# From qkv to attention: the last tile rotated first, its rows for quad 0 stored and loaded apart, 16 more maxima before the stage's end

**Trace summary.** The page is one execution under the profiler, slowest core; times in us unless marked ns, Lnnn a source line. Parts: engine busy times, 40 slices in busy tenths (PEclk is TensorE's granted clock), DMA queues, the critical chain, the costliest instruction groups (busy, mean ns, idle before and its releaser), DMA issues. The chain is left out here.

```text
span 700.7 us, 10021 instructions; the slowest of 8 cores (689.9 to 700.7 us)
## 1 busy us (share of the span) xinstructions
PE 591.6 (84%) x3288; PEld 347.6 (50%) x3288; DVE 494.9 (71%) x1210; ACT 277.6 (40%) x611; POOL 239.8 (34%) x362
## 2 busy tenths in 40 slices
PE   2589652999999989979756998999999999897986
PEld 1367432979797878868521232333333333323433
DVE  2289998455555487978777786888788888604884
ACT  1142131313131431212210365676677767794222
POOL 0359860304241415636535131323232332334000
PEclk9799885899999999989955698999999999999998
DMA  7702204200000010135548995552707000000000
GB/s 143 258 1 71 78 2 101 103 1 1 0 1 1 1 60 31 61 120 186 175 117 142 170 237 106 76 85 41 121 1 122 2 1 3 3 1 1 0 1 30
DMA packets 46387, 46.55 MB, mean 66 GB/s; under 512 B 7680, under 2 KB 33152, under 8 KB 46336
## 3 DMA queue, kind: packets, MB, share of 16 engines
q1 hardware_dynamic: 46336, 45.92, 28.7%
HBM read 34.70 MB, written 11.01 MB: 65 GB/s over the span
## 5 line engine op out<-in xcount | busy, mean ns | idle before, releaser
L1427 ACT ACTIVATE c_pt<-psum 128x512 f32<-128x512 f32 (+3 forms) x384 | 163.2, 494 | 101.7 <-PE psum L1547 100.0
L1404 POOL TENSOR_SCALAR_AFFINE_SELECT c_pt<-c_pt 128x128 f32<-128x128 f32 x256 | 72.1, 292 | 185.0 <-ACT c_pt L1427 180.2
L173 DVE CUSTOM_DVE_ANT_0 c_junk<-psum,mixed 128x512 bf16<-128x512 f32 (+3 forms) x240 | 111.0, 484 | 29.6 <-PE psum L164 29.2
L164 PE MATMUL psum<-ks,qs 96*128 96x512 bf16 (+3 forms) x288 | 93.4, 347 | 9.4 <-DVE row_mx L176 3.6
L176 DVE TENSOR_REDUCE row_mx<-psum 128x1 f32<-128x512 f32 x128 | 87.7, 685 | 12.5 <-PE psum L164 11.9
L1547 PE MATMUL psum<-qs,ks 99*128 99x512 bf16 (+3 forms) x288 | 82.6, 333 | 4.5 <-DMA qs<-c_mp 3.8
L1562 PE MATMUL psum<-c_pt,vs 128*32 128x512 f32 (+3 forms) x768 | 82.7, 503 | 2.9 <-ACT c_pt L1427 2.0
L1547 PEld LDWEIGHTS psum<-qs,ks 99*128 99x128 bf16 x288 | 26.5, 98 | 62.7 <-ACT c_pt L1427 40.7
L943 POOL TENSOR_TENSOR b_room<-b_room 128x256 f32<-128x256 f32 x32 | 21.3, 669 | 98.5 <-ACT b_room L1007 98.5
L164 PEld LDWEIGHTS psum<-ks,qs 96*128 96x128 bf16 x288 | 28.7, 100 | 49.0 <-DVE row_mx L173 18.8
L446 POOL TENSOR_TENSOR a_prod<-a_qkv 128x2048 f32<-128x2048 f32 x8 | 39.2, 4894 | 40.0 <-DVE a_qkv L350 40.0
(11 more groups left out here) (245 smaller groups left out, 1185.6 us busy)
## 6 DMA issues: line engine op xcount, KB each, us to landing
ks<-k_scr SPq DMA_DIRECT2D x36, 128.0 KB, 4.4
qs<-q_scr SPq DMA_DIRECT2D x36, 128.0 KB, 7.1
v_scr<-b_v SPq DMA_DIRECT2D x8, 512.0 KB, 2.9
vs<-v_scr SPq DMA_DIRECT2D x8, 512.0 KB, 9.6
stage<-in_w SPq DMA_DIRECT2D x6, 512.0 KB, 6.0
stage<-in_up SPq DMA_DIRECT2D x4, 512.0 KB, 9.0
stage<-in_down SPq DMA_DIRECT2D x4, 512.0 KB, 3.3
q_scr<-b_room SPq DMA_DIRECT2D x6, 256.0 KB, 2.9
```

Source lines behind the costliest of these rows:

```text
L164: return nc.tensor.matmul(psum_part[:, 0:hi - lo], q[0:KR, h, i * P:(i + 1) * P], k[0:KR, h, lo:hi], start=True, stop=True)
L173: return nc.vector.tensor_tensor_reduce(out=junk[:, 0:w], in0=psum_part[:, 0:w], in1=causal[:, 512 - w:512], scale=1.0, scalar=-3.4e38, op ...
L1404: nc.gpsimd.affine_select(out=blk, in_=blk, compare_op=ALU.is_ge, fill=0.0, base=0, pattern=[[1, P]], channel_multiplier=-1).then_inc(c_af, 1)
L1427: nc.scalar.activation(pt[:, p % (2 * QH), 0:w], psum[:, bank, 0:w], ACT.Exp, scale=SCALE3).then_inc(c_ex, 1)
```

**Timings so far.**

| | us |
|---|---|
| time before, median of 3 | 703.06 (702.08 to 704.8) |
| the profiled execution's own time | 702.38 |
| its span, slowest core (core 4) | 700.7 |
| spans of the 8 cores | 689.9 to 700.7 |
| PE busy | 591.6 (84%) |
| DVE (VectorE) busy | 494.9 (71%) |
| ACT (ScalarE) busy | 277.6 (40%) |
| POOL (GpSimd) busy | 239.8 (34%) |

**Task.**

```python
def _L1_attn_ref(hidden_states, qkv_w, qkv_b, out_w, out_b):   # S = 1024, E = 512, H = 32 heads, D = 16
    qkv = hidden_states @ qkv_w + qkv_b
    q, k, v = jnp.split(qkv, 3, axis=-1)          # each to (b, s, H, D)
    ...
    q = _rope(q, cos, sin)                        # concat([x1*cos - x2*sin, x2*cos + x1*sin])
    k = _rope(k, cos, sin)
    scores = jnp.einsum('bqhd,bkhd->bhqk', q, k) * scale
    scores = scores + (1.0 - causal) * MASK_VAL
    probs = jax.nn.softmax(scores, axis=-1)
    ctx = jnp.einsum('bhqk,bkhd->bqhd', probs, v).reshape(b, s, e)
    return ctx @ out_w + out_b

x = x + _layernorm(_L1_attn_ref(_layernorm(x, axis=-1), ...), axis=-1)
```

**Change tried.** The last tile's `rotated` comes ahead of all maxima. TensorE computes 3 units of scores (not 6) before it turns the last tile; VectorE takes 7 maxima between the rotation and the remainder of the last tile, 3 between that and the third part, and then 22 more, 16 of them moved from the next stage (tiles 4 and 5), so that 32 of quad 0's 48 units stand ahead of the stage boundary. The stores of the last two tiles are split: rows 0 to 127 of q and k (quads 0 and 1), all three parts in one store each, go first and on ScalarE's queue (`b_q0`); quad 0's q of these columns is then loaded on ScalarE's queue and its k on SyncE's, both still in stage b; the remaining rows 128 to 511 are stored after that, three stores on each queue (`b_ql`). In the next stage SyncE waits for `b_ql` and goes on to quad 1's loads. The wait on `c_one`, for the rows of ones set by GpSimd, is taken per step.

```diff
--- before.py
+++ after.py
@@ -143,6 +143,8 @@
         STORES = 2 * N_PARTS
         b_vo = sem("b_vo")
         b_qo = sem("b_qo")
+        b_q0 = sem("b_q0")
+        b_ql = sem("b_ql")
         q0_half = [sem(f"q0_half{c}") for c in range(3)]
 
         def units(heads, order=(7, 0, 6, 1, 5, 2, 4, 3)):
@@ -154,6 +156,7 @@
             + units(range(QH), range(TILES // 2, TILES - 2)) + units(range(QH), range(TILES - 2, TILES))
         LAST_UNITS = len(units(range(QH), range(TILES - 2, TILES)))
         HALF_UNITS = len(units(range(QH), range(TILES // 2)))
+        EARLY_UNITS = len(FIRST_UNITS) - LAST_UNITS
         SLOTS = 3
         c_ap = sem("c_ap")
         c_ac = sem("c_ac")
@@ -178,6 +181,8 @@
         def load_stacks(sp, n, q, k, cols, done):
 
             for scr, dst, parts in ((k_scr, k, K_PARTS), (q_scr, q, Q_PARTS)):
+                if dst is None:
+                    continue
                 for c, part in enumerate(parts):
                     sp.dma_start(dst[c * HD:(c + 1) * HD, :, cols],
                                  scr[part, n * QH * HD:(n + 1) * QH * HD, cols]
@@ -661,6 +666,15 @@
                 nc_eng.tensor_tensor(parts[t // 2 % 2][:, 2, :, half], rest[:, :].rearrange("p (c n) -> p c n", n=P),
                                      parts[t // 2 % 2][:, 1, :, half], ALU.subtract).then_inc(b_p3, 1)
 
+            LAST_COLS = slice(S - 2 * P, S)
+            LAST_PARTS = parts[(TILES // 2 - 1) % 2]
+
+            def store_last(eng, j):
+
+                for part in range(N_PARTS):
+                    eng.dma_start((q_scr, k_scr)[j][part, P:E, LAST_COLS].rearrange("(c p) n -> p c n", p=P),
+                                  LAST_PARTS[:, part, j * KC + 1:(j + 1) * KC, :]).then_inc(b_ql, 16)
+
             with nc.Block() as block:
                 @block.sync
                 def _(sp):
@@ -696,7 +710,9 @@
 
                     sp.wait_ge(b_qo, (TILES // 2 - 1) * STORES * 16)
                     load_stacks(sp, 0, quad0_q, quad0_k, slice(S // 2, S - 2 * P), q0_half[1])
-                    store_parts(TILES - 1)
+                    sp.wait_ge(b_q0, 2 * 16)
+                    load_stacks(sp, 0, None, quad0_k, slice(S - 2 * P, S), q0_half[2])
+                    store_last(sp, 1)
 
                 @block.vector
                 def _(dve):
@@ -918,19 +934,17 @@
                         rotate(t)
                         if t >= 1:
                             rest_of_qk(t - 1)
-                        if t == TILES - 1:
-                            early(0, 4)
                         rotated(t)
                         if t == TILES - 1:
-                            early(4, 7)
+                            early(0, 7)
                         if t == 1:
                             norm_block2(G - 1)
                         if t == 2:
                             add_block2(G - 1)
                     rest_of_qk(TILES - 1)
-                    early(7, 9)
+                    early(7, 10)
                     third_part(dve, nc.vector, TILES - 1)
-                    early(9, HALF_UNITS)
+                    early(10, EARLY_UNITS)
 
                 @block.gpsimd
                 def _(pool):
@@ -1078,6 +1092,13 @@
                         if t == 2:
                             finish(x3_tmp[:, :, part], GT)
                     two_parts(TILES - 1)
+                    act.wait_ge(b_p3, TILES)
+                    for j, scr in enumerate((q_scr, k_scr)):
+                        act.dma_start(scr[:, 0:P, LAST_COLS].rearrange("a p n -> p a n"),
+                                      LAST_PARTS[:, :, j * KC, :]).then_inc(b_q0, 16)
+                    act.wait_ge(b_q0, 2 * 16)
+                    load_stacks(act, 0, quad0_q, None, LAST_COLS, q0_half[2])
+                    store_last(act, 0)
 
                 @block.tensor
                 def _(pe):
@@ -1211,9 +1232,11 @@
 
                     pe.wait_ge(q0_half[0], STACKS * 16)
                     pe.wait_ge(b_vs, TILES)
-                    early(0, 6)
+                    early(0, SLOTS)
                     turn_qk(TILES - 1)
-                    early(6, HALF_UNITS)
+                    early(SLOTS, HALF_UNITS)
+                    pe.wait_ge(q0_half[1], STACKS * 16)
+                    early(HALF_UNITS, EARLY_UNITS)
 
         b_stack.close()
 
@@ -1349,8 +1372,7 @@
                         load_stacks(sp, n, qs[u], ks[u], slice(0, S), c_ld[u])
                         load_values(n, u)
 
-                    sp.wait_ge(b_qo, TILES // 2 * STORES * 16)
-                    load_stacks(sp, 0, quad0_q, quad0_k, slice(S - 2 * P, S), q0_half[2])
+                    sp.wait_ge(b_ql, STORES * 16)
                     sp.wait_ge(b_vo, TILES * 16)
                     sp.sem_inc(c_ld[0], STACKS * 16)
 
@@ -1388,8 +1410,10 @@
                     for u in range(4):
                         if u == 2:
 
-                            pool.wait_ge(b_qo, TILES // 2 * STORES * 16)
+                            pool.wait_ge(b_ql, STORES * 16)
                         nc.gpsimd.memset(ks[u][KR:KM, :, :], 1.0).then_inc(c_one, 1)
+
+                    pool.wait_ge(c_one, 4)
 
                     def mask(n, u):
 
@@ -1493,7 +1517,7 @@
                                 continue
                             k += 1
 
-                    for k, unit in list(enumerate(FIRST_UNITS))[HALF_UNITS:]:
+                    for k, unit in list(enumerate(FIRST_UNITS))[EARLY_UNITS:]:
                         slot_max(unit, k % SLOTS, 0, k)
                     join(0, 0, LATE)
                     peak_parts(LATE % SLOTS, LATE)
@@ -1569,6 +1593,8 @@
                     def step(n, last, u, loaded, ahead=True, beyond=True):
                         behind = last is not None
                         pe.wait_ge(c_mrow, n * 48 + 48)
+                        if n < 4:
+                            pe.wait_ge(c_one, n + 1)
                         k = 0
                         for what, a in schedule(ahead, beyond, behind):
                             slot = slot_of(n, behind, k)
@@ -1594,17 +1620,14 @@
                                     turn(last, a, slot, used, n)
                                 k += 1
 
-                    pe.wait_ge(q0_half[1], STACKS * 16)
-                    for k, unit in list(enumerate(FIRST_UNITS))[HALF_UNITS:]:
-                        if k == len(FIRST_UNITS) - LAST_UNITS:
-                            pe.wait_ge(q0_half[2], STACKS * 16)
+                    pe.wait_ge(q0_half[2], STACKS * 16)
+                    for k, unit in list(enumerate(FIRST_UNITS))[EARLY_UNITS:]:
                         score_unit(unit, k % SLOTS, 0, k)
                     peak(0, LATE % SLOTS, LATE)
                     pe.wait_ge(c_ld[1], LOADS * 16)
                     for k, unit in enumerate(units(range(1))):
                         score_unit(unit, (LATE + 1 + k) % SLOTS, 1, LATE + 1 + k)
                     pe.wait_ge(c_ld[0], LOADS * 16)
-                    pe.wait_ge(c_one, 4)
                     step(0, None, 0, LOADS * 16)
                     for it in range(0, QUADS // 4 - 1):
                         for u in range(1, 5):
```

**Estimate beforehand.** Bound taken: a chain of last tile's q and k, store, reload, VectorE's maxima, quad 1's loads. Local gains counted only through those loads' 2.3 us earlier start: 703.1 - 2.3 = 700.8 us, range 698.6 to 703.2.

**Effect.** Change in run time: -0.55%.

The changed kernel takes 700.21 us (median of 18 runs, 698.04 to 703.7), the kernel before beside it 703.63 us (18 runs). The ratio is 0.9945, interval 0.9923 to 0.9967: 3.9 us less (2.3 to 5.4). Differences in us are worked out from the ratios of the record, which are not exactly the quotients of two medians. In the experiments the medians, ratios and intervals leave out executions in which the cores of one die ran at a lower clock and took longer. The profiled execution took 701.81 us, its span is 700.1 us on core 0, the slowest; the spans go from 690.2 to 700.1 us. PE is busy for 587.4 us (591.6 before), DVE for 495.0 (494.9).

The account below looks back on a forecast made before the run.

Parts of the forecast that it names:

- a change within 0.5%: Whole kernel: time within 0.5% of the kernel before, chance 0.67; faster by over 0.5% had 0.25.
- an earlier start of the attention: Quad 1's first pieces, at 391.9 in the kernel before, were to come 2.3 us earlier with quad 1's loads.
- the third part 2.1 us forward: Last tile, rotation put ahead of the maxima: third part ends near 356.9 instead of 359.0, 2.1 us earlier.
- Boundary and last maxima: VectorE's 22 maxima end at 367.6, next stage starts near 369; the last 16 end near 378.3 instead of 382.5.
- The 9.3 us put on the last 16 maxima: Quad 0's last 16 maxima behind the stage boundary: said to take 9.3 us by rows 2 of the profile.
- The reload: Quad 0's q and k: two small stores and two queues bring it home near 366 instead of 372.6, off the path.
- that quad 1's loads start at the boundary: SyncE's quad 1 loads, 2.5 MB: start held by the later stage boundary, at 369 instead of 371.3.
- That the first pieces move with the start of these loads: Quad 1's loads are transfer bound and move with their start; the first pieces move by the same 2.3 us.
- that the attention behind the first piece keeps its length: After the first pieces: the steady attention and everything behind keep their lengths.
- The way to the slower side: Boundary held until 375 or later, quad 1's loads 4 us later, time 707; slower by over 0.5% had chance 0.08.

**Why the prediction was right in its direction and total, and wrong in its path.**

Times here are told from the start of VectorE's last evacuation of q and k, and unless a core is named they are means over the eight cores of one traced execution of each kernel.

**The total.** Forecast were 2.3 us less, range 698.6 to 703.2 us. Measured are 700.21 us and a ratio of 0.9945 to the kernel before, 3.9 us less (2.3 to 5.4). The forecast stands at the low edge of that. Most of the chance (0.67) was put on a change within 0.5%; the ratio is 0.55%, just beyond that bound. That the total came out near is in good part luck: the 2.3 us were to come from an earlier start of the attention, and it did not start earlier.

**The main cause** is the order around the last tile, its rotation taken ahead of the maxima. It was said to bring the third part 2.1 us forward; it brought it 1.8 us forward (from 16.0 to 14.2 us, on every core). Put alone into the kernel before, this order (with 3 instead of 6 units of scores ahead of the turn) took the time to 0.9935 (0.9901 to 0.9969), 4.6 us less, as much as the whole change; the mean span of a core fell by 2.3 us, and in its trace quad 1's loads started 2.0 us and quad 1's first exponential 3.8 us earlier. Taken out of the changed kernel it left 0.9970 (0.9943 to 0.9997) of the time before, 2.1 us less, and 0.9 us in the mean span. The parts do not add up by their middle values (4.6 and 2.1 against 3.9), their intervals allow it. What the split stores and the moved maxima give on top of the rotation is not settled: without it they gave those 2.1 us (0.2 to 4.0), on top of it nothing that the runs show.

**Boundary and last maxima: right.** The stage boundary was forecast 26 us after the last evacuation and fell at 25.5; quad 0's maxima were forecast done at 35.2 and were joined at 36.0 us (41.6 before). The 9.3 us put on the last 16 maxima are not in the rows named: from PE's start on them to the join it is 10.0 us before (372.58 to 382.59 us on core 4) and 10.0 after (365.32 to 375.33 on core 0).

**The reload: sooner by much, but not off the path on every core.** It was forecast home near 366 us on the scale of the trace before, 23 us after the last evacuation. It landed at 24.8 us, where it had landed at 31.5: at 22.2 to 23.3 us on four cores, where quad 0's maxima were joined at 35.0 us, and at 26.8 to 27.5 on the four others, where they were joined at 36.8 to 37.6. On the slowest core PE still waited 2.00 us for it. The early stores let it start 4.3 us after the third part, where the six stores of before took 6.8. From first issue to last landing it took 6.4 us on two queues against 8.8 on one, though cores differ by more than that (5.0 to 8.0 and 6.9 to 10.4); the three kernels traced with one queue took 8.0 to 8.8 us, the five with two 5.7 to 7.0. The Trainium skill, page "DMA: Bandwidth & Descriptors", section "Issuing engines are not separate DMA queues", says that DMAs of all issuing engines run on the same 16 DMA engines and interleave, so that a second issuer saves only issue time. The traces agree: the issues took 2.75 us side by side instead of 5.5 in a row, and the reload was shorter by 2.4 us, no more than those 2.75.

**Failed: that quad 1's loads start at the boundary.** The sum took them from 28.2 us after the last evacuation to 26 and moved the first pieces by 2.3 us. They started at 28.7 us, later than before (28.3), and at 31 us on four of eight cores, since SyncE waits ahead of them for the late stores, which the change puts behind the reload: on the slowest core these were issued by 362.45 us and let the loads go at 369.46, 7 us later, where the six stores of before took 3.2 us from their last issue. The first exponential came at 50.4 us instead of 49.7: 0.7 us later, not 2.3 earlier. With the wait moved behind those loads, which need none of the late rows, the loads started at 24.9 us and the first exponential came at 45.7, on every core earlier than before. The prediction read the loads' wait from the boundary alone and left this one out. That the first pieces move with the start of these loads did hold: the first exponential came 20.4 to 21.7 us behind it in the means of all eight kernels.

**Failed: that the attention behind the first piece keeps its length.** Quad 0's step, from the first exponential to quad 1's first, took 36.5 us before and 34.6 after. Its first part did keep its length: the three rows of quad 1's maxima were ready 25.9 to 26.2 us after the first exponential in the means of all eight kernels. But the step ends only when these rows have landed, and their store stands in SyncE's queue behind the loads of quads 2 and 3 and twelve loads of constants: before, it waited 3.05 us to be issued. Taking only those twelve out of its way brought the kernel before to 0.9887 (0.9844 to 0.9931) of its time, 8.0 us less, with ScalarE's idling ahead of quad 1 down from 6.35 to 0.27 us. So in the kernel before an earlier or later first exponential is hidden as long as the rows are ready before the queue has come round, and how soon the queue gets going behind quad 0's maxima counts as well. They were joined 5.5 us earlier, and the loads of quad 2 started 2.0 us earlier (43.4 instead of 45.4 us); the rows' store was issued 0.6 us earlier and quad 1's first exponential came 1.2 us earlier, at 85.0 instead of 86.2. The 5.5 us shrank on the way, by 1.8 us in a cast that had to wait for GpSimd, and by the three stores of quad 0's rows, whose issue took 4.7 to 6.4 us instead of 1.9 on the four cores where quad 1's loads had started late and were still under way. There the late start was not hidden: these four reached quad 1's first exponential at 88.0 us in the mean, the four others at 82.0, and on one of them the rows went out the moment they were ready.

**What stays open.** The traces of one execution each give the changed kernel 1.2 us at quad 1's first exponential, the timed runs 3.9 us (2.3 to 5.4). The milestone scatters by 6 to 8 us over the cores of these two traces and the time is that of the slowest one; one more kernel was traced that is the kernel before up to its first exponential, and it had that exponential 1.2 us earlier, so 1.2 us between two traces prove nothing by themselves. The two traced executions also reached the last evacuation 1.2 us apart (336.5 and 337.7 us), with the same program ahead of it. So the size of the whole change rests on the timed ratio. Of the path, the third part (1.8 us), the landing of the reload (6.7 us) and the join of the maxima (5.5 us) are clear of this scatter, and the 2.0 us at quad 2's loads and the 1.2 us at quad 1's first exponential are not by much or not at all. That the changed kernel loses by giving up the rotation's order (0.9970 against 0.9945) is likely and not certain, as those intervals overlap. The split stores and the moved maxima were not put alone into the kernel before.

**The way to the slower side** that was named, a boundary held until 375 us (32 us after the last evacuation) by the 16 moved maxima or a late reload, did not come about: the boundary fell at 24.8 to 26.7 us on every core. Without the moved maxima the changed kernel took 0.9977 (0.9936 to 1.0019), so no cost of them is seen. The other half of that way, quad 1's loads starting later than before, did come about on four cores, by 2.1 to 3.9 us, through the wait for the late stores.

**What to carry to other kernels.**

Do not stop the sum of a chain at the first instruction of the next stage; look also at what ends that stage's first step. Where one queue carries this step's last small transfer behind bulk loads, that transfer waits twice, for its issue (3.05 us here) and for its landing (3.0 us longer), and the order of the queue can be worth more (8.0 us here, for moving twelve loads) than the overlap around the start. When a store is split in an urgent and a late part, go through every wait that the old store released, and give each the part that it needs: here quad 1's loads needed rows of the early part, and waited for the late one. A producer's first link is cheap to move, here one add placed ahead of four maxima, as what hangs on it shifts with it (the third part by 1.8 us on every core). Before comparing two traces of a kernel whose time is that of the slowest core, look at all cores: here one pair of cores showed the reload no shorter on two queues, and the means of eight showed 2.4 us.

**What the runs showed of the hardware.**

A small cast of VectorE took up to eleven times as long beside a memset of GpSimd. In the changed kernel the memsets run later than before (from 25.5 instead of 19.9 us after the last evacuation of q and k), the cast comes earlier, and they meet. GpSimd's timeline, core 0:

```profile
367.85 10.41 POOL L1414 MEMSET ks<- 3x4096 bf16 x3
```

VectorE's, the parts of quad 0's rows:

```profile
376.39 0.28 DVE L1481 SCALAR_TENSOR_TENSOR c_mr<-psum,c_mp 32x128 f32<-32x128 f32 x1
376.70 1.63 DVE L1484 CAST c_mp<-c_mr 32x128 bf16<-32x128 f32 x1
378.37 0.28 DVE L1485 TENSOR_TENSOR c_mp<-c_mr,c_mp 32x128 bf16<-32x128 f32 x1
```

The memsets end at 378.26 us, the cast at 378.33. It takes 0.21 us in the kernel before and 1.5 to 2.4 us in this one, while the reductions from PSUM and the instruction just before it, with one input in PSUM, keep their length under the same memsets (0.69 and 0.28 us). The Trainium skill, page "SBUF — State Buffer", section "Who interferes with whom", says that a cast of VectorE in a mode with two ports and GpSimd's instructions take one shared pair of ports in turns, each for a whole instruction; the trace agrees in that the cast ends with the memset.

The rotation's add, with both inputs in SBUF, was slowed too: it takes 2.29 us in the kernel before, core 4, where it starts at 350.03 us under GpSimd's third part of the tile before, and 1.22 us in the changed kernel, where it ran ahead of that part.

```profile
349.13 2.12 POOL L661 TENSOR_TENSOR stage<-b_rest,stage 128x1024 bf16<-128x1024 f32 x1 [1.32 <-ACT stage L1040]
```

The issue of a transfer takes longer while bulk loads are under way: the three stores of quad 0's rows, 8 KB each, took 1.84 to 1.96 us to issue on every core of the kernel before, and 4.7 to 6.4 us on the four cores of the changed kernel where the loads of quad 1's stacks and of the values, 2.5 MB, had started late.
